# Expert stages of a four-layer hybrid: who waits for a scatter's landing, where the outputs are transposed and summed, and which engine takes the inverse deviations

**Trace summary.** How to read it: one execution, slowest core, us unless ns; L and a number is a source line. 1 busy time by engine, 2 the same in 40 slices (tenths; PEclk the granted TensorE clock), 3 DMA queues, 4 the chain that set the end, 5 groups by cost and what they waited for, 6 DMA issues and landing times. The chain is left out here.

```text
span 1335.0 us, 21031 instructions
## 1 busy us (share of the span) xinstructions
PE 995.0 (75%) x6233; PEld 789.2 (59%) x6233; DVE 982.5 (74%) x2691; ACT 679.0 (51%) x1124; POOL 494.5 (37%) x397
## 2 busy tenths in 40 slices
PE   3353535665775499909999999999999999728995
PEld 1132225655764377607877777777777777616773
DVE  5889877554675399745778787877887887647994
ACT  2464651000443499916555555455545455207994
POOL 0354652000577257741112232323122223230777
PEclk9676766677766699959999999999999999958998
DMA  2083944995422433420001111000000000025331
GB/s 70 9 180 81 189 64 90 198 198 135 146 75 64 161 101 107 154 63 9 16 9 33 33 32 31 28 8 28 28 27 27 29 20 19 19 63 185 98 96 47
DMA packets 121452, 99.11 MB, mean 74 GB/s; under 512 B 8417, under 2 KB 108590, under 8 KB 121384
## 3 DMA queue, kind: packets, MB, share of 16 engines
q1 hardware_dynamic: 112252, 85.96, 27.0%
q0 software_dynamic: 8192, 11.90, 2.8%
q10 hardware_dynamic: 940, 0.54, 0.2%
HBM read 69.05 MB, written 34.47 MB: 78 GB/s over the span
## 5 line engine op out<-in xcount | busy, mean ns | idle before, releaser
L1554 POOL TENSOR_TENSOR b_sf<-b_h,b_sk 128x512 f32<-128x512 f32 x64 | 87.8, 1373 | 384.1 <-DVE b_h L1787 384.0
L1580 PE MATMUL b_pH<-b_xih,b_Wh_high 128*128 128x512 f32 x256 | 106.0, 414 | 25.1 <-DVE b_bb L1779 25.1
L1223 POOL DMA_INDIRECT x<-e_o,e_token x64 | 84.0, 1313 | 57.6 <-DVE e_o L1369 35.6
L1580 PE MATMUL b_pH<-b_xih,b_Wh_low 128*128 128x512 f32 x256 | 101.6, 397 | 0.0
L1580 PE MATMUL b_pH<-b_xil,b_Wh_high 128*128 128x512 f32 x256 | 101.2, 395 | 0.0
L1082 PE MATMUL pY<-VG,toep 128*128 128x64 f16 (+4 forms) x1920 | 68.7, 202 | 43.6 <-DVE VG L1067 36.2
L1360 DVE TENSOR_TENSOR e_htl<-e_hf,e_hth 128x512 fp32r<-128x512 f32 x128 | 85.9, 688 | 19.9 <-ACT e_hth L1309 19.8
L1580 PE MATMUL b_pZ<-b_xih,b_Wz_high 128*128 128x512 f32 x256 | 100.0, 390 | 0.0
L1580 PE MATMUL b_pZ<-b_xih,b_Wz_low 128*128 128x512 f32 x256 | 99.7, 390 | 0.0
L1580 PE MATMUL b_pZ<-b_xil,b_Wz_high 128*128 128x512 f32 x256 | 99.6, 389 | 0.0
L1223 POOL DMA_INDIRECT out<-e_o,e_token x64 | 78.3, 1223 | 56.3 <-DVE e_o L1369 37.6
(11 more groups left out here) (279 smaller groups left out, 2982.5 us busy)
## 6 DMA issues: line engine op xcount, KB each, us to landing
toep<-filt_rows SPq DMA_DIRECT2D x16, 1408.0 KB, 16.9
slots<-empty SPq DMA_DIRECT2D x2, 4224.0 KB, 38.4
w1f<-in_L_ffn_W SPq DMA_DIRECT2D x32, 256.0 KB, 3.0
w2f<-in_L_ffn_W SPq DMA_DIRECT2D x32, 256.0 KB, 2.9
e_rows<-slots SPq DMA_DIRECT2D x2, 3696.0 KB, 13.6
U<-in_L_attn_a_u SPq DMA_DIRECT2D x8, 512.0 KB, 4.2
o_rows<-in_L_attn_a_u SPq DMA_DIRECT2D x8, 512.0 KB, 4.7
x<-o_rows SPq DMA_DIRECT2D x8, 512.0 KB, 3.2
```

What stands on the lines that cost most here:

```text
L1223: pool.indirect_dma_start(out=out, out_offset=bass.IndirectOffsetOnAxis(ap=token[:, par, j:j + 1], axis=0), in_=O[:, par, j, :], in_offset ...
L1554: pool.tensor_tensor(SF[:, m, :], H[:, par, m, :], SK[:, par, m, :], ALU.add).then_inc(s_done, 1)
L1580: last = pe.matmul(dst, w[i], x[j], start=start and n == 0, stop=stop and n == len(PARTS) - 1)
```

**Old kernel.**

- three runs, median: 1339.02 us
- profiled execution: 1336.81 us, span 1335.0 us
- granted TensorE clock, mean of the span: 0.858
- PE / DVE / ACT / POOL busy: 995.0 / 982.5 / 679.0 / 494.5 us
- end of the mixer, 333 to 444 us: PE / DVE / ACT / POOL busy of 111: 68.66 / 66.53 / 38.26 / 77.47 us
- second expert stage, 1215 to 1310 us: the same, of 95: 93.83 / 89.09 / 94.78 / 60.14 us
- its tail, 1310 to 1335 us: the same, of 25: 8.77 / 7.93 / 6.46 / 18.14 us

**Task.**

```python
x = L0_attn_a_u
x = x + _L0_attn_a_ref(_layernorm(x), ...)      # convolution by FFT, two gates, out @ w_out + b_out
x = x + _L0_ffn_ref(_layernorm(x), ...)         # experts
x = x + _L0_attn_b_ref(_layernorm(x), ...)      # recurrence, 512 wide
x = x + _L0_ffn_ref(_layernorm(x), ...)         # the same experts again

def _L0_ffn_ref(x, Wg, bg, W1, b1, W2, b2):     # 16 experts, capacity 512 tokens, hidden 512
    score = softmax(xf @ Wg + bg); gate = max(score); idx = argmax(score)
    pos = running count of the token's expert;  keep = pos < cap
    buf = zeros((n_exp, cap, d)).at[idx, safe_pos].add(where(keep, xf, 0))
    h = relu(einsum('ecd,edh->ech', buf, W1) + b1)
    y = einsum('ech,ehd->ecd', h, W2) + b2
    out = where(keep, y[idx, safe_pos] * gate, 0)
```

**Patch.** GpSimd issues an expert's four scatters as soon as the sums are there and waits for landings only at the end of the stage; VectorE, before it writes a buffer again, waits for the scatters of the expert two before. TensorE transposes an output in the second quarter, behind the transposed rows, and no more in the third; VectorE sums it ahead of the last quarter's low part and of `norm`. At the mixer's end VectorE itself computes the inverse deviation, by a bit estimate and three Newton steps, and GpSimd does nothing there but scatter, each batch as soon as its slots are known.

```diff
 # build_mixer_out, GpSimd
-            pool.tensor_tensor(rstd, sm[:, 2, :], power[:].broadcast_to([P, N]), ALU.pow).then_inc(nm_ready, 1)
-            ...
-            pool.tensor_tensor(sm[:, 3, :], sm[:, 4, :], rstd, ALU.mult).then_inc(nm_ready, 1)
             for b in range(B):
-                if b >= 2:
-                    send(b - 2, range(HF))
-                deviation(b)
-                if b >= 2:
-                    send(b - 2, range(HF, N))
-            for b in (B - 2, B - 1):
                 send(b, range(N))
 # build_mixer_out, VectorE, stats(b)
-                nc.vector.tensor_scalar(sm[:, 4, :], total, -0.5, None, ALU.mult)
-                nc.vector.scalar_tensor_tensor(var, var, 1.0 / D, gap, ALU.mult, ALU.add).then_inc(v_ready, 1)
+                c.link(nc.vector.scalar_tensor_tensor(var, var, 1.0 / D, gap, ALU.mult, ALU.add))
+                rstd, t2 = rows_of(b)[:, :, C_RSTD], sm[:, 4, :]
+                c.link(nc.vector.tensor_scalar(rstd.bitcast(I32), var.bitcast(I32), -0.5, 1597463007.0, ALU.mult, ALU.add))
+                for _ in range(3):
+                    c.link(nc.vector.tensor_tensor(t2, rstd, rstd, ALU.mult))
+                    c.link(nc.vector.scalar_tensor_tensor(t2, t2, -0.5, var, ALU.mult, ALU.mult))
+                    c.link(nc.vector.scalar_tensor_tensor(rstd, t2, 1.5, rstd, ALU.add, ALU.mult))
+                nc.vector.scalar_tensor_tensor(sm[:, 3, :], total, -0.5, rstd, ALU.mult, ALU.mult).then_inc(nm_ready, 1)
 # build_experts, GpSimd, step(e)
-                    if j == 1 and exists(e - 1):
-                        release(e - 1, 1 - par)
 # build_experts, TensorE, step(e)
-                    if k == 2 and exists(e - 2):
-                        transpose_out(e - 2, par)
-                    if k == 1 and exists(e + 1):
-                        transpose_rows(e + 1)
+                    if k == 1:
+                        if exists(e + 1):
+                            transpose_rows(e + 1)
+                        if exists(e - 2):
+                            transpose_out(e - 2, par)
 # build_experts, VectorE
-            def add(e, par):
+            def add(e, par, again=True):
                 dve.wait_ge(o_ps, e + 1)
-                dve.wait_ge(rows_free, e + 1)
+                if again:
+                    dve.wait_ge(sent[par], 8 * SC * (e - par))
 # build_experts, VectorE, step(e)
                 low_weights(e, par, W2F, W2, w2_high, w2_low)
+                if exists(e - 2):
+                    add(e - 2, par, not isinstance(e, int) or e >= 4)
                 low_hidden(e, par, 3)
                 if exists(e + 2):
                     ...
                     norm(e + 2)
-                if exists(e - 2):
-                    add(e - 2, par)
```

More of the change, by code:

```diff
@@ L335, in build_mixer_out @@
         keepers, oh, run = sb("keepers", [P, NE, J1], BF16), sb("oh", [P, NE, J1], BF16), sb("run", [P, NE, J1], BF16)
-        idx, power = sb("idx", [P, NT], I32), sb("power", [P, 1])
+        idx = sb("idx", [P, NT], I32)
         pZ, pO, pX, pL, pC = ps("pZ", [P, L]), ps("pO", [P, L]), ps("pX", [P, L]), ps("pL", [P, FREE]), ps("pC", [P, FREE])
         pL, pC = (p[:, 0:N * NE].rearrange("p (j e) -> p j e", e=NE) for p in (pL, pC))
-        (w_landed, filled, parts_ready, z_ps, z_ready, o_ps, rows_ready, chain, v_ready, nm_ready, xn_ready, xt_ps, xt_ready,
+        (w_landed, filled, parts_ready, z_ps, z_ready, o_ps, rows_ready, chain, nm_ready, xn_ready, xt_ps, xt_ready,
          lg_ps, small, expin, exped, onehot, count_ps, slots_ready, sent, stored) = (sem(x) for x in (
-             "w_landed filled parts_ready z_ps z_ready o_ps rows_ready chain v_ready nm_ready xn_ready xt_ps xt_ready "
+             "w_landed filled parts_ready z_ps z_ready o_ps rows_ready chain nm_ready xn_ready xt_ps xt_ready "
              "lg_ps small expin exped onehot count_ps slots_ready sent stored").split())
@@ L372, in _ @@
             pool.memset(keepers[:], 1.0).then_inc(filled, 1)
-            pool.memset(power[:], -0.5).then_inc(filled, 1)
-            pool.wait_ge(filled, 6)
+            pool.wait_ge(filled, 5)
             for k in range(3):
                 pool.memset(ones3[32 * k:32 * k + 1, :], 1.0).then_inc(filled, 1)
-            pool.wait_ge(filled, 9)
+            pool.wait_ge(filled, 8)
             pool.memset(keepers[:, :, 0:1], 0.0).then_inc(filled, 1)
@@ L382, in _ @@
             pool.wait_ge(keep["cleared"], N_FILLS + 32)
-            def deviation(b):
-                pool.wait_ge(v_ready, b + 1)
-                rstd = rows_of(b)[:, :, C_RSTD]
-                pool.tensor_tensor(rstd, sm[:, 2, :], power[:].broadcast_to([P, N]), ALU.pow).then_inc(nm_ready, 1)
-                pool.wait_ge(nm_ready, 2 * b + 1)
-                if b:
-                    pool.wait_ge(xn_ready, 2 * b)
-                pool.tensor_tensor(sm[:, 3, :], sm[:, 4, :], rstd, ALU.mult).then_inc(nm_ready, 1)
             def send(b, tiles):
@@ L416, in norm @@
             def norm(b):
-                act.wait_ge(nm_ready, 2 * b + 2)
+                act.wait_ge(nm_ready, b + 1)
                 for h in range(2):
@@ L490, in _ @@
             pe.wait_ge(w_landed, 32)
-            pe.wait_ge(filled, 10)
+            pe.wait_ge(filled, 9)
             pe.wait_ge(parts_ready, 7)
@@ L520, in constants3 @@
                 c.link(nc.vector.tensor_tensor(part[2][:], rest[:], part[1][:], ALU.subtract))
-                dve.wait_ge(filled, 6)
+                dve.wait_ge(filled, 5)
                 for k in range(3):
@@ L559, in stats @@
                 if b:
-                    dve.wait_ge(nm_ready, 2 * b)
+                    dve.wait_ge(xn_ready, 2 * b)
                 c.wait()
@@ L1163, in build_experts @@
         (first_rows, other_rows, xn_ready, xt_ps, x_high, x_low, w1_high, w1_low, w2_high, w2_low, h_ps, h_high, h_low,
-         y_ps, y_ready, o_ps, o_ready, rows_free) = (sem(x) for x in (
+         y_ps, y_ready, o_ps, o_ready) = (sem(x) for x in (
              "first_rows other_rows xn_ready xt_ps x_high x_low w1_high w1_low w2_high w2_low h_ps h_high h_low "
-             "y_ps y_ready o_ps o_ready rows_free").split())
+             "y_ps y_ready o_ps o_ready").split())
         sent = [sem("sent0"), sem("sent1")]
@@ L1171, in build_experts, with experts @@
         rows = slots.rearrange("(e p j) d -> p e j d", e=NE, j=SC)
[L1175 to L1179, removed]
+        def experts(eng, step, first=2):
+            for e in range(first):
+                step(e, e % 2)
+            with eng.Fori(first // 2, NE // 2 - 1) as i:
                 step(2 * i, 0)
@@ L1210, in _ @@
             last_token = pool.snap(limit)
[L1211 to L1216, removed]
             def step(e, par):
@@ L1226, in step @@
                     ).then_inc(sent[par], 16)
-                    if j == 1 and exists(e - 1):
-                        release(e - 1, 1 - par)
             experts(pool, step)
-            release(NE - 1, 1)
+            for par in range(2):
+                pool.wait_ge(sent[par], 16 * SC * (NE // 2))
         @block.tensor
@@ L1394, in _ @@
             norm(1)
-            experts(dve, step)
+            experts(dve, step, first=4)
             add(NE - 2, 0)
```

**Outcome.** New time over old: 1.0155, so slower.

The changed kernel takes 1357.42 us in the median of four runs (1356.04 to 1360.82), against 1337.47 us for the kernel before (1334.33 to 1339.55): a ratio of 1.0155, 95% interval 1.0125 to 1.0185. It is slower by 20 us. The profiled execution took 1357.44 us, its span is 1355.6 us.

A forecast was written before the change was run, and what follows sets the result against it. The prediction took the expert steps to be bound by full ScalarE and a once-a-step loop through `norm`. It summed 1339 + 5 (second expert stage) + 2.5 (first) + 3.7 (mixer's end) to about 1350 us, range 1336 to 1360.

The forecast's parts named there:

- `norm` lies on a ring that goes round once a step: Expert steps: the sum, put ahead of `norm`, lengthens each step by 0.6 us, at most 0.8; 7 us a stage.
- The small slacks: Expert steps: unnamed slack on the loop through `norm`, for which the forecast took 0.6 us a step instead of 0.8.
- the ends of the expert stages give back: Expert stages' tails: scatters start about 2 us sooner; the first also loses a 2.6 us wait; net +5 and +2.5 us.
- The mixer's end: VectorE's ten linked operations a batch cost 7 us in all; GpSimd's shorter tail gives some back, net +3.7 us.
- five batches: Mixer's end: the batches in each of which about 1.4 us of VectorE's 2.0 us of new work stays, 7 us.
- The terms of loss: Forecast costs: 7 us in each expert stage from the delayed `norm`, 7 us at the mixer's end from VectorE's operations.
- The returns: Forecast time given back: 2 us in each expert stage, 2.5 us more in the first, 3.3 us at the mixer's end.
- The way to the other side: Unseen loop slack hides `norm`'s 1.1 us, VectorE's new operations hide too, shorter tails remain: 1330 us; over 0.5% faster: 0.13.

**Why the prediction was right, and where its terms missed.**

**The main cause is two rings of waits that VectorE's new work was put into.** In the expert stages the sum of the outputs was set ahead of `norm`, the normalised rows of the expert two ahead: a step, one pass of the loop over the experts, went from 6.75 to 7.50 us. With `norm` put ahead of the sum and of the last quarter's low part, and all else as changed, it took 6.78 us and the kernel 1341.25 instead of 1357.42 us. At the mixer's end VectorE got ten linked operations a batch: the row means of the eight batches stood 92.9 us apart, first to last, instead of 80.4, and with six of the ten left out 83.5. The ring there is VectorE's wait for TensorE's projection of the next batch, which waits in turn for a product that VectorE makes behind the added work. Together the stages grew by 8.9 us (mixer), 3.8 and 7.8 us (experts).

**That `norm` lies on a ring that goes round once a step: right, and sized too small.** The ring is `norm`, TensorE's transposes, ScalarE's copy and third quarter, VectorE's low parts, `norm`. The forecast was 0.6 us a step, at most 0.8 (the sum's 1.12 us less the 0.31 us that VectorE had waited). The trace has 0.75, and its waits show the ring: 0.91 us ahead of the transposes where there were 0.17, 0.43 us ahead of ScalarE's copy, 0.61 us ahead of the third quarter's low part. The small slacks that the forecast took off were almost absent. Over twelve steps that is 8.8 us in the first stage and 8.9 in the second, for 7 forecast. With the sum put back behind `norm` a step took 6.76 to 6.98 us (once 7.15) in the second stage and the kernel 1346.2 us, so TensorE's earlier transposes and the waits for landings, which stayed, don't explain the 0.75 us.

The Trainium skill, page "Perfetto Trace Analysis", section "Identifying the Most-Contended Engine", says to optimise the engine with the highest occupancy first. By that rule ScalarE was the engine to work on in these steps before, busy for 94.78 of 95 us, and VectorE, at 89.09, had room. Whoever concludes that work in this room is free is refuted by the trace: in the changed kernel no engine is full (ScalarE 84.45, TensorE 83.31, VectorE 79.62 of 91 us), and yet the step is longer, by the order on VectorE. The Trainium skill, section "Optimization Strategy" of the same page, goes from the gaps on an engine to the semaphore that ends them. That way leads here: from 0.43 us on ScalarE to the transposes, and from their 0.91 us to `norm`.

**That the ends of the expert stages give back: right, with sizes that missed both ways.** The forecast took 2 us back in each stage, since the queue of scatters starts earlier, and 2.5 us more in the first, where GpSimd had waited 2.6 us for a landing: that left +5 us in the second stage and +2.5 in the first. Measured were +7.8 and +3.8. In the second stage the last sixteen scatters start 2.1 us sooner after the last `norm`, as forecast, but take 0.7 us longer (22.9 for 22.1), so that from the last `norm` to the end 1.3 us came back. In the first stage 5.1 us came back there (39.2 to 34.1 us), 0.6 more than the forecast had. With the sum behind `norm` and the mixer's end as before, so that mainly the waits had changed, the two expert stages took 1.2 us less and 1.7 us more than before: all in all GpSimd's freedom bought nothing.

**The mixer's end: right sign, under half the size.** The forecast was 1.4 us in each of five batches, 7 us, and a net of 3.7, so 3.3 us back, because GpSimd no longer keeps two batches back; its own figures for that, 14 us and 10, would give 4. The 7 us is the term that missed by most: all seven intervals between batches grew, by 12.5 us together, 1.8 us each. No reason was given for five batches. The longest wait for logits, 7.9 us, which could have hidden the work, is the last batch's and lies behind these intervals. And the wait for logits in the others absorbed little: it fell from 4.0 us to none, but VectorE's waits for TensorE's projections rose from 13.0 to 16.8 us. From the last batch's slots to the load of the first expert stage, 1.2 us came back and not 3.3 (15.3 to 14.1 us): the last two batches' slots come 8.7 us apart and eight scatters take 10.3, so the last batch still queues. Another 1.4 us came back between the last batch's statistics and its slots, and 1.0 us is an earlier start of the whole stage: 12.5 - 1.2 - 1.4 - 1.0 = 8.9 us. With the mixer's end put back to the old program the kernel took 1339.88 us; 8.0 us of that gain are the first load's, and 10.7 us come from the recurrence, which is told of below and isn't the change's (it takes 612.5 us before and 612.6 after).

**The sum.** Forecast were 1350 us, 1336 to 1360, that is 11 us more than before; measured were 1357.42 us, 20 us more. The terms of loss were 7, 7 and 7 us and measured 8.8, 8.9 and 12.5: the losses were forecast three tenths too small, the mixer's most of all. The returns, 9.8 us, came to 10.0, and that was partly luck: 2.4 us of them the forecast hadn't named (the mixer's earlier start and its last batch), and they stand in for what the second stage's scatters and GpSimd at the mixer's end fell short by. The way to the other side, slack on the ring that hides `norm`'s delay, didn't exist.

**What to carry to other kernels.**

Before work is moved earlier on an engine, ask what stands behind it in that engine's order, and whether that goes round through other engines and back: on such a ring, work put ahead lengthens every round by all that the waits on it don't take up (here 0.75 of 1.12 us), though each engine has idle time. The remedy here was in the order alone, and worth 16 us: what feeds the ring first, what only feeds a queue after it. And a stage that no edit touched has to be timed too, before a gain or a loss of the whole is put down to the edit.

**What the runs showed of the hardware that wasn't expected.**

The recurrence, the stage between the two expert stages, has the same program in all kernels. It took 612.5 and 612.6 us before and after, and 612.6 and 610.6 us in the two kernels that only reordered VectorE's expert steps. It took 601.9 and 604.3 us in the two that joined changed expert stages with the mixer's end as before, and 601.9 us in the one with one Newton step instead of three. In the changed kernel VectorE stands idle once in each of five rounds of the loop, ahead of the first operation of the round, and the profile shows nothing that it waits for ("issue"). The view of the waits, VectorE, in the recurrence (engine, line, releaser, us in total, times, longest):

```profile
DVE b_sl L1749 <- issue: 14.4, 5, 3.0
```

and in the kernel with the changed expert stages and the mixer's end as before:

```profile
DVE b_sl L1760 <- issue: 1.5, 5, 0.3
```

The DMA queues of the page differ in one line, the packets of an instruction queue. For the changed kernel:

```profile
q14 instruction: 49, 0.40, 0.1%
```

and for that other kernel:

```profile
q14 instruction: 23, 0.19, 0.0%
```

The kernel before has 49 as well, and the two kernels with other expert orders 50 and 49; all four idle 14.2 to 14.4 us in this way. The other two of the short kind have 23, and 1.5 us. So in some builds VectorE loses about 2.9 us in each of five rounds, and in others 0.3 us, and the builds that lose it move 26 or 27 more packets of instructions. The Trainium skill, page "Runtime: NRT & Kernel Launch", section "Instruction fetch mechanics", says that a taken branch whose target isn't among the two pages at hand makes the sequencer fetch it first. These packets and waits agree with that, but no row shows a fetch in the idle time itself. That the place of the loop in the program decides it is argued from here; no run moved the loop alone. It is worth 8 to 11 us of 1340, as much as the mixer's part of the change, and it comes and goes with edits elsewhere.
